# Value weights applied behind retrieval, and fp32 in place of split fp32r products over 64 rows

### Which function is being tuned?

```python
h = einsum('btkh,ohk->bto', emb[clip(x + offsets)], W) + b           # 9 window rows x 64
n = layernorm(h)
key_phase   = tanh(tanh(n @ kw1.T + kb1) @ kw2.T + kb2) * pi          # 32 phases
query_phase = tanh(tanh(n @ qw1.T + qb1) @ qw2.T + qb2) * pi
value = n @ vw.T + vb
mem_real = cumsum(cos(key_phase) * value); mem_imag = cumsum(sin(key_phase) * value)
h = h + sum(mem_real * cos(query_phase) + mem_imag * sin(query_phase)) / sqrt(positions * 32)
n = layernorm(h)
H = gelu(n @ W1 + b1)                                                 # 256 hidden
probs = softmax(H @ Wg + bg); e = argmax(probs)                       # 8 experts
h = h + probs[e] * (H @ Wd[e] + bd[e])
```

### What does the change do?

- Value products, their bias addition, their two PSUM jobs and the value tile are gone. The masked scores multiply the rows `raised` = scaled + 1 - mean*rstd, one VectorE instruction of 128x512, with the means in a small one before it. The rows of `raised` have a mean of one over the channels.
- `v_w` is the centred value weight plus bias/64. Retrieved is brought back to tokens by eight products with `v_w` in place of four transposes, into two banks, so the addition to h is made in two instructions.
- Encode, up and scores are one fp32 product for each half in place of three fp32r products. The splits into high and low for the weights of these, the normed rows, the keys and the queries are gone.
- The squares for the first layer norm, which are written over `scaled`, wait for `raised_ready`.

```diff
-    2: [("retrieved", 2), ("down_bias", 3), ("conv", 0)],
-    3: [("retrieved_tok", 2), ("weights_ch", 3), ("ffn_in", 2), ("conv_tok", 0)],
-    4: [..., ("hidden0", 1), ("value0", 1), ("phase_k", 1)],
-    5: [..., ("hidden1", 1), ("value1", 1), ("phase_q", 1)],
+    2: [("retrieved", 2), ("retrieved_tok1", 2), ("down_bias", 3), ("conv", 0)],
+    3: [("retrieved_tok0", 2), ("weights_ch", 3), ("ffn_in", 2), ("conv_tok", 0)],
+    4: [..., ("hidden0", 1), ("phase_k", 1)],
+    5: [..., ("hidden1", 1), ("phase_q", 1)],
...
# GpSimd
-                if runs(i, LAG_FEATURES):
-                    key_remainder(eng, i - LAG_FEATURES)
...
# ScalarE
+                    if s == 1 and (not isinstance(group, int) or group > 0):
+                        eng.wait_ge(raised_ready, group)
...
-                    normed_high(eng, 1, "attn_in", i)
+                    copy_out(eng, normed[1][:, :], "attn_in", i)
...
# VectorE
-                link(V.tensor_copy(v_hi[:, :], bank[7][:, P:P + D]))
-                V.tensor_tensor(v_lo[:, :], bank[7][:, P:P + D], v_hi[:, :].bitcast(fp32), ALU.subtract)\
+                V.scalar_tensor_tensor(v_w[:, :], v_b[:, :], 1.0 / D, bank[7][:, P:P + D], ALU.mult, ALU.add)\
                     .then_inc(s_weights_ready, 1)
...
-            def split_features(g):
...
-            def normed_low(eng, s, job, i):
...
+                def row_means():
+                    V.scalar_tensor_tensor(mean_rstd[:, :, :], sums[1][:, :].rearrange("p (h s) -> p s h", h=2), 1.0 / D,
+                                           rstd[1][:, :].rearrange("p (h s) -> p s h", h=2), ALU.mult, ALU.mult)\
+                        .then_inc(mean_ready, 1)
+
+                def raise_rows():
+                    g = i - LAG_FEATURES
+                    eng.wait_ge(mean_ready, g + 1)
+                    V.scalar_tensor_tensor(raised[:, :, :, :].rearrange("p s h d -> p (s h) d"),
+                                           scaled[1][:, :, :, :].rearrange("p s h d -> p (s h) d"), 1.0,
+                                           over_last(mean_rstd[:, :, :].rearrange("p s h -> p (s h)"), D),
+                                           ALU.add, ALU.subtract).then_inc(raised_ready, 1)
...
                 if attend:
-                    wait_full(eng, "retrieved_tok", i)
-                    h = tiles_of(h_all, i - LAG_ATTEND).rearrange("p (h s) d -> p h s d", h=2)
-                    V.tensor_tensor(h, h, by_half(3), ALU.add).then_inc(free[3], 1)
-                    wait_taken(eng, "retrieved_tok", i)
+                    for half in range(2):
+                        wait_full(eng, f"retrieved_tok{half}", i)
+                        four = bass.ds((i - LAG_ATTEND) * GT + 4 * half, 4)
+                        b = BANK_OF[f"retrieved_tok{half}"]
+                        V.tensor_tensor(h_all[:, four, :], h_all[:, four, :],
+                                        bank[b][:, 0:4 * D].rearrange("p (t d) -> p t d", t=4), ALU.add)\
+                            .then_inc(free[b], 1)
...
                 if conv:
                     picks(0)
-                values()
+                if features:
+                    if not early(i):
+                        row_means()
+                    raise_rows()
...
# TensorE, scores (encode and up are changed alike)
-                        eng.wait_ge(feature_ready, 2 * (i - LAG_ATTEND) + 2)
+                        eng.wait_ge(sine_ready, 2 * (i - LAG_ATTEND) + 2)
...
-                        for m, (key, query) in enumerate(products):
-                            for half in range(2):
-                                last = T.matmul(bank[b][:, at], key[rows, first:first + P], query[rows, first:end],
-                                                start=(m == 0), stop=(m == 2))
+                        for half in range(2):
+                            last = T.matmul(bank[b][:, at], key[rows, first:first + P], query[rows, first:end],
+                                            start=True, stop=True)
...
# TensorE, retrieve
+                    eng.wait_ge(raised_ready, i - LAG_ATTEND + 1)
...
-                                    value[:, 4 * half + 2 * seq + part, :],
+                                    raised[:, 2 * seq + part, half, :],
...
+                def retrieved_back():
...
+                    for s in range(4):
+                        for half in range(2):
+                            rows = slice(half * D, (half + 1) * D)
+                            b = BANK_OF[f"retrieved_tok{half}"]
+                            last = T.matmul(bank[b][:, s * D:(s + 1) * D], retrieved[rows, s * P:(s + 1) * P], v_w[rows, :],
+                                            start=True, stop=True)
...
-                    channel_to_token(retrieved, "retrieved_tok", i)
+                    retrieved_back()
                 encode()
                 later_windows(3, 4)
...
                 later_windows(5)
-                values()
                 later_windows(6, 7)
```

More of the change, by code:

```diff
@@ L127, in build @@
         centre = sb("centre", [P, P])
-        kq_hi = sb("kq_hi", [P, P], fp32r)
-        kq_lo = sb("kq_lo", [P, P], fp32r)
+        kq_w = sb("kq_w", [P, P])
         v_raw = sb("v_raw", [P, D])
[L131 to L134, removed]
+        v_w = sb("v_w", [P, D])
+        up_w = sb("up_w", [P, HIDDEN])
         down_hi = sb("down_hi", [P, 2, EXPERTS * D], fp32r)
@@ L170, in build @@
         squares = {s: scaled[s][:, :, :, :].rearrange("p s h d -> p (s h) d") for s in (1, 2)}
-        normed_hi = {s: sb(f"normed_hi{s}", [P, HALF], fp32r) for s in (1, 2)}
-        normed_lo = {s: sb(f"normed_lo{s}", [P, HALF], fp32r) for s in (1, 2)}
+        normed = {s: sb(f"normed{s}", [P, HALF]) for s in (1, 2)}
         hidden = sb("hidden", [P, GT * P])
@@ L176, in build @@
         feature = turn
-        key_hi, key_lo = (sb(f"key_{part}", [P, HALF], fp32r) for part in ("hi", "lo"))
-        query_hi, query_lo = (sb(f"query_{part}", [P, HALF], fp32r) for part in ("hi", "lo"))
-        value = sb("value", [P, GT, D])
+        raised = sb("raised", [P, GT // 2, 2, D])
+        mean_rstd = sb("mean_rstd", [P, GT // 2, 2])
         attn = sb("attn", [P, 2, 2, 3 * P])
@@ L249, in build @@
         rstd_ready = {s: sem(f"rstd_ready{s}") for s in (1, 2)}
-        normed_hi_ready = {s: sem(f"normed_hi_ready{s}") for s in (1, 2)}
         encode_begun = sem("encode_begun")
-        values_begun = sem("values_begun")
+        tokens_begun = sem("tokens_begun")
+        mean_ready = sem("mean_ready")
+        raised_ready = sem("raised_ready")
         up_begun = sem("up_begun")
@@ L255, in build @@
         sine_ready = sem("sine_ready")
-        feature_hi_ready = sem("feature_hi_ready")
-        feature_ready = sem("feature_ready")
         scores_begun = sem("scores_begun")
@@ L273, in build @@
         chain_setup = sem("chain_setup")
-        LN_STEPS, SOFT_STEPS, ADD_STEPS, SETUP_STEPS = 6, 7, 8, 11
+        LN_STEPS, SOFT_STEPS, ADD_STEPS, SETUP_STEPS = 6, 7, 8, 8
         ZEROED, CONSTS_EARLY, CONSTS, FEATURE_LOADS, FFN_LOADS = 5, 6, 8, 23, 23
@@ L445, in inverse_root @@
                     .then_inc(rstd_ready[s], 1)
[L447 to L451, removed]
             def body(eng, i):
@@ L541, in later_windows, with square @@
                         windows(*which)
-                def square(s, group, job, j):
-                    wait_taken(eng, job, j)
+                def square(s, group, jobs, j):
+                    for job in jobs:
+                        wait_taken(eng, job, j)
+                    if s == 1 and (not isinstance(group, int) or group > 0):
+                        eng.wait_ge(raised_ready, group)
                     eng.sem_inc(square_begun, 1)
@@ L570, in body @@
                     if i == 1:
-                        square(1, 0, "conv_tok", 0)
+                        square(1, 0, ("conv_tok",), 0)
                     windows(4, 5, 6, 7, 8, 9)
@@ L613, in body @@
                 if attend:
-                    square(2, i - LAG_ATTEND, "retrieved_tok", i)
+                    square(2, i - LAG_ATTEND, ("retrieved_tok0", "retrieved_tok1"), i)
                 if early(i):
-                    square(1, i, "conv_tok", i)
+                    square(1, i, ("conv_tok",), i)
                 if features:
@@ L632, in body @@
                 if attend:
-                    normed_high(eng, 2, "ffn_in", i)
+                    copy_out(eng, normed[2][:, :], "ffn_in", i)
                 if conv and not early(i):
@@ L704, in split_feature_weights @@
                 dve.wait_ge(s_centred, 1)
-                link(V.tensor_copy(kq_hi[:, :], bank[7][:, 0:P]))
-                V.tensor_tensor(kq_lo[:, :], bank[7][:, 0:P], kq_hi[:, :].bitcast(fp32), ALU.subtract)\
-                    .then_inc(s_weights_ready, 1)
-                link(V.tensor_copy(v_hi[:, :], bank[7][:, P:P + D]))
-                V.tensor_tensor(v_lo[:, :], bank[7][:, P:P + D], v_hi[:, :].bitcast(fp32), ALU.subtract)\
```

(89 more changed lines are left out.)

4 lines of the change are left out of this document (removed), and 4 rows, old and new, of the table BANK_JOBS.

### What did one profiled run look like?

One profiled execution on the slowest core, in us unless ns is written; L12 is line 12 of the kernel. 1 busy time (PEld: TensorE's weight loads), 2 busy tenths in 40 slices (PEclk: granted clock), 3 DMA queues, 4 the chain that ended last, 5 costly groups with the idle time before them and its releaser, 6 DMA issues.

```text
span 616.8 us, 11628 instructions
## 1 busy us (share of the span) xinstructions
PE 557.7 (90%) x3690; PEld 378.7 (61%) x3690; DVE 475.0 (77%) x969; ACT 343.6 (56%) x563; POOL 410.9 (67%) x435
## 2 busy tenths in 40 slices
PE   2775889999999999999999999999999999887774
PEld 2443647576766766675757677676767576554543
DVE  4025557698997979797989889797979798889663
ACT  1434557566666566575757566665657566543230
POOL 6560443777777777777777777777788755527446
PEclk9995879999999999999999999999999999999878
DMA  5751222314032323233140413232322300000000
GB/s 155 202 149 34 78 78 59 96 22 117 33 102 68 94 77 94 77 79 91 39 125 11 117 49 94 77 94 77 84 86 59 111 19 0 1 18 16 3 17 18
DMA packets 32890, 43.45 MB, mean 70 GB/s; under 512 B 24422, under 2 KB 24678, under 8 KB 32870
## 3 DMA queue, kind: packets, MB, share of 16 engines
q0 software_dynamic: 10240, 37.76, 21.2%
q1 hardware_dynamic: 22630, 5.43, 4.1%
HBM read 38.98 MB, written 4.19 MB: 70 GB/s over the span
## 4 chain that ended last, share of the span: by engine, by line
PE 72%; ACT 10%; DVE 8%; issue 4%; POOL 3%; DMA 2%; POOLq 0%; ACTq 0%; DVEq 0%
PE bank L1025 27%; PE bank L1000 10%; PE bank L1010 10%; PE bank L1102 5%; PE bank L984 4%; PE bank L1165 4%; PE bank L1237 3%; ACT L594 3%; ACT act L583 3%; PE bank L1148 2%; POOL window L428 2%; PE bank L1068 2%; PE bank L976 2%; DMA window<-in_emb,start 1%; ACT normed_hi L515 1%
## 5 line engine op out<-in xcount | busy, mean ns | idle before, releaser
L428 POOL DMA_INDIRECT window<-in_emb,start x128 | 129.5, 1012 | 38.7 <-issue 36.3
L462 POOL TENSOR_TENSOR add<-picked 128x512 f32<-128x512 f32 x64 | 85.2, 1332 | 75.9 <-DVE picked L777 62.7
L1025 PE MATMUL bank<-down_hi,act_hi 128*128 128x512 f32 x256 | 108.5, 424 | 3.2 <-DVE logits L875 2.0
L1025 PE MATMUL bank<-down_lo,act_hi 128*128 128x512 f32 x256 | 102.1, 399 | 0.0
L1025 PE MATMUL bank<-down_hi,act_lo 128*128 128x512 f32 x256 | 101.8, 398 | 0.0
L777 DVE TENSOR_TENSOR picked<-bank,weight 128x512 f32<-128x512 f32 x128 | 86.6, 686 | 19.3 <-PE bank L1025 14.0
L523 ACT ACTIVATE window_t<-bank 128x512 f32<-128x512 f32 (+1 forms) x156 | 86.2, 593 | 27.2 <-PE bank L1000 26.9
L1000 PE MATMUL bank<-ident,window 128*128 128x128 f32 (+1 forms) x640 | 94.7, 290 | 6.6 <-DMA window<-in_emb,start 4.1
L1000 PEld LDWEIGHTS bank<-ident,window 128*128 128x128 f32 (+1 forms) x640 | 73.7, 149 | 23.1 <-issue 7.5
L444 POOL TENSOR_TENSOR rstd<-variance,minus_half 128x8 f32<-128x8 f32 x32 | 55.2, 1725 | 35.3 <-DVE variance L750 35.2
L1010 PE MATMUL bank<-window_t,conv_wt 128*64 128x512 f32 (+1 forms) x320 | 72.9, 602 | 1.5 <-ACT window_t L523 0.8
(11 more groups left out here) (159 smaller groups left out, 1070.1 us busy)
## 6 DMA issues: line engine op xcount, KB each, us to landing
out_h<-result SPq DMA_DIRECT2D x16, 256.0 KB
window<-in_emb,start POOLq DMA_INDIRECT x128, 3.9
picked<-in_wd SPq DMA_DIRECT2D x2, 256.0 KB
picked<-in_bd SPq DMA_DIRECT2D x16, 2.0 KB
picked<-in_conv_w SPq DMA_DIRECT2D x1, 144.0 KB
conv_wt<-in_conv_w SPq DMA_DIRECT2D x1, 128.0 KB
picked<-in_w SPq DMA_DIRECT2D x2, 64.0 KB
x_rows<-in_x SPq DMA_DIRECT2D x1, 64.0 KB, 1.9
```

Source lines behind the costliest of these rows:

```text
L428: eng.indirect_dma_start(out=window[:, t, 0:WINDOW], out_offset=None, in_=emb, in_offset=bass.IndirectOffsetOnAxis(ap=start8[:, t:t + 1], ...
L462: chain(G.tensor_tensor(add4[:, :, :], picked[:, two, 0:4 * D], picked[:, two, 4 * D:8 * D], ALU.add))
L1025: last = T.matmul(bank[b][:, :], a[:, k, cols], w[:, k, :], start=(k == 0 and n == 0), stop=(k == 1 and n == 2))
```

### How long did it take before?

| | before |
|---|---|
| median of 3 runs | 618.12 us |
| the profiled execution, its span | 618.83 us, 616.8 us |
| mean granted TensorE clock | 0.963 of full |
| TensorE matmuls busy | 557.7 us (90%), 3690 instructions |
| VectorE, ScalarE, GpSimd busy | 475.0 (77%), 343.6 (56%), 410.9 us (67%) |
| chain of waits, by engine | TensorE 72%, ScalarE 10%, VectorE 8%, GpSimd 3%, issue 4% |
| granted clock in slices 4 and 5 of 40 (46 to 77 us) | 5 tenths |
| one remainder of normed rows (L765), mean | 685 ns |
| twelve score products of a sequence, in the chain at 361.02 us | 0.64 us |

### Faster or slower?

Change in run time: -2.5%.

The kernel after takes 602.70 us (median of 6 runs, 601.12 to 604.60), the kernel before beside it 617.78 us (6 runs). The ratio is 0.9745 (95% interval 0.9722 to 0.9768): 15 us off, 2.5%.

What follows compares the result with a forecast made beforehand. Steady iterations were taken as bound by a chain of waits through TensorE, nearly gapless, then once through ScalarE; -6.5 us steady, -6 filling and -2.5 draining summed to -15, giving 603 us, range 596 to 611.

Steps and rivals of the forecast that it cites:

- -6.5 us in the steady iterations: Steady iterations: -0.5 us taken for each of 13 iterations, as not all of TensorE's net -0.7 us arrives.
- TensorE's work per steady iteration: TensorE: value products -1.46 us, retrieved +0.45, encode +0.06, up twice +0.1, scores about 0.1 gained per sequence; net about -0.7.
- one of the two score gains hidden: TensorE scores, steady iterations: about 0.1 us gained per sequence, one of them hidden.
- The cap: VectorE's way to the exponential, ahead of ScalarE's copies of windows 6 to 9: loses 0.68 us, gains 0.15, so -0.5.
- the price of 0.68 us for the remainder of normed rows: VectorE's way to the exponential, steady iterations: one remainder of normed rows leaves, counted in full at 0.68 us.
- The filling: Filling iterations: value blocks, additions, query remainder and other splits, about 10 us on the chain, less 1.5; taken as -6.
- The discount: Filling iterations: a third of the gain expected to be lost to the next chain.
- the query remainder: Filling chain: the query remainder leaves it, another 1.66 us, counted within the about 10 us there.
- The draining: Draining iterations: one value block and two remainders lost, -2.5 us.
- The strongest way to the other side: Encode, up, scores: fp32 pairs on row halves not together, 0.85 us more each, some 3 us an iteration; slower 0.05.

Runs made afterwards that it cites:

- the value part alone: Kernel before with only the value change (no value products, raised rows, value weights with retrieved); encode, up, scores keep fp32r products and splits: 612.15 us, ratio 0.9897.
- the fp32 part alone: Kernel after with value products (as eight fp32 products), their additions and banks put back, no splits back: 609.06 us, ratio 0.9832 to before.
- Three other kernels with the same filling program: Kernel after, changed only from iteration 3 on: four transposes more (604.27 us), one VectorE remainder back (602.62), copies of windows 6 and 7 before the exponential (599.26).
- The four kernels made from after: Kernel after with first encode waiting for expert weight splits (605.79 us), four transposes more (604.27), one remainder back (602.62), or window copies 6 and 7 first (599.26).

### Why the prediction held in the sum and not in its parts

The forecast was 603 us (596 to 611), and 602.70 was measured. It was made of -6.5 us in the steady iterations, -6 in the filling ones and -2.5 in the draining ones. In the traces of before and after these are -3.3, -13.2 and +2.2 us. The sum came out because the errors cancel, which is luck.

**The main cause of the outcome** is the filling of the pipeline, iterations 0 to 2 and the step into iteration 3: 13.2 of the 14.3 us by which the span fell are gained before the convolution of iteration 3, and 12.3 of them between those of iterations 1 and 2 (43.75 against 31.44 us). There the work of one group is a single dependent chain, and much of what the change removes stands on it: a block of value products of 2.75 us in iteration 1 and one of 2.58 in iteration 2, the additions of 0.77 us behind each, and the splits on VectorE. The value part made alone takes 8.6 us out of this stretch and the whole kernel to 612.15 us (ratio 0.9897); the fp32 part made alone takes 8.2 us out of it and the kernel to 609.06 us (0.9832); together 12.3, so in this stretch they overlap.

**TensorE's work per steady iteration, forecast at -0.7 us: right.** From start to start, the value products went (-1.46 us), retrieved by the value weights takes 0.91 instead of 0.68 us, encode 1.05 instead of 0.89, the two up blocks 0.96 each instead of 0.80, and the scores 0.75 each, as before within 0.02. That makes about -0.73. The terms were each off and cancel: the way back of retrieved costs 0.23 us where 0.45 was forecast, encode 0.16 where 0.06, each up block 0.16 where 0.1, and the scores gain nothing where 0.1 was forecast for each sequence. The forecast's own terms, with one of the two score gains hidden, add up to -0.85, not to the -0.7 that it took.

**The cap, "-0.5 us" per iteration by the way through VectorE to the exponential: the mechanism right, the size wrong.** The forecast said that ScalarE copies windows 6 to 9 only behind the exponential, which waits for VectorE, and that VectorE's way there gets 0.5 us shorter. The steps fell by 0.28 us (33.63 to 33.35). TensorE's own sequence does not set them any more: four transposes more, 0.44 us in each steady iteration, left the steps at 33.36 us and the time at the ratio of after (0.9745 both). With ScalarE's copies of windows 6 and 7 put ahead of the exponential the steps fall by another 0.24 us, to 33.11, and the kernel to 599.26 us, so it is indeed this way that binds. What failed is the price of 0.68 us for the remainder of normed rows that leaves it. That instruction stood in front of a subtraction, act_lo (it makes the low part of gelu's output), which waits for GpSimd's addition anyway: act_lo grew from 1.17 to 1.76 us, and with the remainder put back it shrank to 1.16 and the kernel took 602.62 us, the same. From the transposes of the convolution to window 8 of the next iteration it is 18.67 us after and was 18.75 before, 0.08 less instead of 0.5.

By the Trainium skill, page "SBUF — State Buffer", section "Who interferes with whom", a VectorE instruction with two inputs in SBUF contends with a GpSimd instruction that reads SBUF. By that rule act_lo waits and a subtraction that reads PSUM does not, and the traces agree: the one took 1.16 to 1.76 us beside the addition of 1.45 us, the other 0.68.

Most of the 0.28 us that did come lies elsewhere, where the forecast did not look. Before, TensorE's transposes of the convolution waited for the second remainder of normed rows, since VectorE held their bank until it had made it. The timeline of TensorE's weight loads shows it before, and after:

```profile
356.66 0.42 PEld L984 LDWEIGHTS bank<-ident,conv_ch 128*128 128x128 f32 x4 [0.45 <-DVE normed_lo L765]
```

```profile
341.19 0.59 PEld L947 LDWEIGHTS bank<-ident,conv_ch 128*128 128x128 f32 x4
```

From the start of the fifth expert block to that of these transposes it is 1.47 instead of 1.66 us, 0.19 of the 0.28. The two parts alone agree: with the value part alone, which keeps that remainder, it is 1.75 us, and with the fp32 part alone, which has no such remainder, 1.49. How the 0.08 and the 0.19 us share in the time of the kernel was not tried.

**The filling, forecast at -6 us: right in its direction, mis-sized by half.** The forecast had about 10 us on the chain, less 1.5 for the new products, and took off a third of the rest because a next chain would take over. Between the convolutions of iterations 1 and 2 it was 12.3 us, and the step between iterations 2 and 3 gave 2.1 us besides (33.44 to 31.36). The discount was wrong, and the list was too short. Encode of iteration 1 came 3.8 us earlier behind the convolution (8.20 against 12.04 us), as it no longer stands behind the splits of the expert weights on VectorE; the fp32 part alone brings it to 8.23. From encode to the next convolution it is 23.24 us instead of 31.71. The value part alone brings this to 23.33 and the fp32 part alone to 27.33, so behind encode the value part gives nearly all, and the query remainder and the other splits little on top of it.

The granted clock has a share in this. In the kernel before it was 0.50 from 46 to 64 us and from 76 to 82 us, and the two value blocks took 2.75 and 2.58 us where one takes 1.46 in a steady iteration: by estimate 2.4 us of the gain are these blocks at the low clock. After, it was 0.89 from 45 to 60 us in the profiled execution. Three other kernels with the same filling program got 0.67 to 0.68 there and took 32.69 to 33.01 us between the convolutions of iterations 1 and 2, where after took 31.44. So 1.3 to 1.6 of the 12.3 us belong to this one execution, and at least 10.7 us are gained in each of the four, against the one trace of before. The six runs of the kernel after show it too: the mean granted clock was 0.982 in those of 601.12 to 602.14 us and 0.976 to 0.979 in those of 603.26 to 604.60. With the first encode made to wait for the splits of the expert weights again, the kernel took 605.79 us (0.9784), 2.4 us more than after for an encode 2.5 us later, at a clock of 0.63. How much of that is the clock was not separated, nor was what the low clock cost the kernel before beyond its value blocks.

**The draining, forecast at -2.5 us: wrong side.** The forecast counted what leaves the engines, a value block and two remainders, and not that TensorE has to wait longer for VectorE then. In this pair of traces the end is 2.2 us longer. In iteration 16 the experts ahead are done before VectorE has scaled the rows for the up products. The scaling took 1.74 us beside an addition of GpSimd (1.25 us from 535.74), against 0.67 us before, when GpSimd stood. Timelines of VectorE before and after:

```profile
551.92 0.67 DVE L756 TENSOR_TENSOR scaled<-h_all,rstd 128x512 f32<-128x512 f32 x1
```

```profile
535.80 1.74 DVE L725 TENSOR_TENSOR scaled<-h_all,rstd 128x512 f32<-128x512 f32 x1 [0.34 <-POOL rstd L438]
```

TensorE stands for 3.90 us, against 1.42 before, and then runs at the lower clock of 1.2 GHz (granted 0.50 from 538 to 542 us), with expert products at 0.43 us from start to start where they take 0.23. Timelines of TensorE before and after:

```profile
552.65 0.66 PE L976 MATMUL bank<-ident,scaled 128*128 128x128 f32 x4 [1.42 <-DVE scaled L756]
...
557.44 0.50 PE L1102 MATMUL bank<-normed_hi,up_hi 64*128 64x512 f32 x2
```

```profile
537.60 1.12 PE L939 MATMUL bank<-ident,scaled 128*128 128x128 f32 x4 [3.90 <-DVE scaled L725]
538.37 0.78 PE L988 MATMUL bank<-down_hi,act_hi 128*128 128x512 f32 x1
538.94 0.63 PE L988 MATMUL bank<-down_lo,act_hi 128*128 128x512 f32 x1
...
545.10 1.13 PE L1063 MATMUL bank<-normed,up_w 64*128 64x512 f32 x4
```

From the transposes to up it is 7.50 us instead of 4.79, which is more than the whole loss. By the Trainium skill, page "TensorE: Matmul & The Clock Gate", section "What's actually happening", the default state of this clock is throttled and activity releases it; the fall behind the idle stretch agrees. The other traces go the same way. With the value part alone TensorE stood for 2.54 us in this place, the granted clock stayed at 1.00 (535 to 550 us) and the stretch from the transposes to up took 4.73 us. With the fp32 part alone, which keeps the value products, it stood for 2.99 us, the clock fell (0.66 from 545 to 550 us) and the stretch took 6.32. The four kernels made from after stood for 3.34 to 3.91 us and took 6.03 to 7.43.

The size of the loss is not firm. From the last convolution to the end of the span these four took 97.40 to 100.58 us, three of them over 100, beside 98.49 before and 100.73 after; the 97.40 is the kernel with one remainder back on VectorE, where the low clock was shorter: granted 1.00 again from 542 us, 2.8 us behind the start of the transposes, while in after it was still 0.50 at 543 us, 5.4 us behind it. With the value part alone it was 99.36 us at the full clock in this place, 0.9 us more than before without a low clock, so part of the loss has another cause, which stays open. None of the seven traces of changed kernels but that one shows a shorter end than before.

**The strongest way to the other side**, fp32 products on the two row halves that do not run together (near 650 us), did not happen: both encode products of 512 columns are through in 1.05 us.

### What carries over to other kernels?

Price a software pipeline in three parts. In the steady part a removal counts only as far as the loop that binds it, which may run through other engines than the busy one, and a few idle instructions added in one place show the slack there cheaply. In the filling part what leaves the single chain counts without a discount for the next chain, but two removals can overlap: alone they took 8.6 and 8.2 us off one stretch here, together 12.3. A part of a few iterations needs more than one trace, as the same filling took 31.44 us in one and 32.69 to 33.01 in three others. And an instruction in front of one that waits for another engine is worth nothing when it goes.

### What did the runs show of the hardware?

- Two fp32 products over 64 rows each, 128 output rows and 512 columns, on the two row halves, take 0.96 to 1.05 us together at the full clock, and three pairs of fp32r products 0.80 to 0.89. One fp32 product is thus 0.16 us dearer for each pair than three fp32r ones here, and it needs no splits.
- Sixteen issues of an fp32 product with 64 columns took 0.91 us, 57 ns each, against 61 ns for each of the 24 fp32r value products.
- Four transposes, 0.51 us from start to start, in front of a wait of TensorE cost nothing in this loop, though TensorE is busy 90%: the step stayed at 33.36 us.
- VectorE's instructions with two inputs in SBUF took longer beside an addition of GpSimd: act_lo 1.16 to 1.76 us against 0.68 to 0.69, and the scaling of the rows 1.74 against 0.67.
- TensorE's clock fell to 1.2 GHz behind idle stretches of 2.80 us (first encode waiting) and 3.90 us (draining), and stayed at 2.4 GHz behind those of 1.42 us (draining before) and 2.54 us (draining with the value part alone). Yet it fell behind one of 1.40 us in the filling of the kernel before (granted 0.98 from 74 to 76 us, 0.50 from 76 to 78), so these waits alone do not tell when it falls.
- The same filling program was granted 0.89 of the clock from 45 to 60 us in one trace and 0.67 to 0.68 in three others.
